# Normalisation shared between DVE and ACT, router logits with x stationary, and the two ends of the recurrent pipeline written out

### Which function is being tuned?

```python
xn = layernorm(x)                                  # no scale, no shift
# recurrent block on xn (HID 384, GHID 512)
u = rmsnorm(xn, gamma1) @ W_in.T ; gate, v = split(u)
v = causal_depthwise_conv(v, conv_w, conv_b)       # 4 taps
forget, inp = split(v @ W_gates.T + b_gates)
alpha = exp(-8 * softplus(forget_base) * sigmoid(forget))
h = linear_scan(alpha, sqrt(1 - alpha**2 + 1e-6) * sigmoid(inp) * v)
x2 = xn + (gelu(gate) * h) @ W_out.T
gate2, v2 = split(rmsnorm(x2, gamma2) @ W_grow.T)
s = x2 + (gelu(gate2) * v2) @ W_shrink.T
# mixture of experts on xn (8 experts, top 2)
top_vals, top_idx = top_k(xn @ router_w.T, 2) ; w = softmax(top_vals)
m = sum_k w[k] * (relu(xn @ w1[e_k])**2 @ w2[e_k])
out = x + s * silu(m)
```

### What was edited?

Three places are rewritten.

- First part: of a group's four quarters, two are normalised by DVE as before and two by ACT, as x * rstd + shift with a new small DVE operation for the shift. The logits are computed with the turned x as the stationary operand and the router's 8 columns moving, so that they arrive with tokens on partitions; the ACT copy and the four PE transposes that turned them are gone, and they are copied one group earlier. One more block of expert weights (five instead of four of 16) has its low half made by DVE instead of GpSimd.
- The decay rate is computed at the start of the expert part.
- Third part: the first period is written out in another order (weight sets go through six PSUM banks, the inputs and gates of batches 0 and 1 are interleaved, the scan of batch 0 and its output projection are drawn in). The last three periods are one written-out `drain`: the scan of the last batch L goes ahead of other work, tiles no longer needed hold the last batch's expert rows and x, the last product of batch L goes to four banks and is stored in quarters. M is the batch before L.

```diff
-        BY_DVE = 4
+        BY_DVE = 5
+        BY_DVE_Q = 2
...
+            def normalise(g, i, a, first):
+                j = a % 2
+                act.wait_ge(shift_ready, g + 1)
+                if not first:
+                    act.wait_ge(xn_stored[j], 16 * (AHEAD // 2 * i + a // 2))
+                    act.wait_ge(xT_psum, g - 1)
+                for q in range(BY_DVE_Q, GROUP):
+                    ins = act.activation(xn[:, j, q], xa[:, a, q], ACT.Identity, bias=shift[:, j, q:q + 1],
+                                         scale=rstd[:, j, q:q + 1])
+                ins.then_inc(xn_act, 1)
...
                         deviations(g + 1, (j + 1) % 2, first and j == 0)
+                        normalise(g + 1, i + (j + 1) // AHEAD, (j + 1) % AHEAD, first and j == 0)
                     act.wait_ge(xT_psum, g + 1)
...
-                    if not (first and j == 0):
-                        copy_logits(g - 1, (j + 1) % 2)
                     if first and j in (1, 2):
                         high_weights(j - 1, (w1_in, w2_in)[j - 1])
+                    if last and j >= 2:
+                        high_weights(j, late_in[j - 2])
...
-                for k in range(KD):
-                    mm = pe.matmul(pf_ps[0:E, j, 0:GC], rT[:, k], xT[:, j, k], start=(k == 0), stop=(k == KD - 1))
-                mm.then_inc(lgT_psum, 1)
-
-            def turn_logits(g, j):
+                room(pe, logits_copied, g - 1)
                 for q in range(GROUP):
-                    tr = pe.transpose(lg_ps[:, j, q * E:(q + 1) * E], lgT[:, j, q * P:(q + 1) * P], ident[0:E, 0:E])
-                tr.then_inc(lg_psum, 1)
+                    for k in range(KD):
+                        mm = pe.matmul(lg_ps[:, j, q * E:(q + 1) * E], xT[:, j, k, q * P:(q + 1) * P], rT[:, k],
+                                       start=(k == 0), stop=(k == KD - 1))
+                mm.then_inc(lg_psum, 1)
...
+                dve.scalar_tensor_tensor(shift[:, j], mv[:, j, :, 0], -1.0, rstd[:, j], ALU.mult,
+                                         ALU.mult).then_inc(shift_ready, 1)
...
-                for q in range(GROUP):
+                for q in range(BY_DVE_Q):
                     ins = dve.tensor_scalar(xn[:, j, q], xa[:, a, q], mv[:, j, q, 0:1], rstd[:, j, q:q + 1],
                                             ALU.subtract, ALU.mult)
...
             for n in range(RING):
                 step(n, n, 0)
+                if n in (1, 2, 3, 4, 5):
+                    rates_terms(((9,), (7,), (5,), (3,), (1,))[n - 1])
+                elif n == 6:
+                    rates_end()
...
+        def turned_weights(n):
+            return A_ps[:, n] if n < 4 else O_ps[:, n % 2]
...
+        def last_bank(q):
+            return (O_ps[:, 0], O_ps[:, 1], T_ps[:, 0], T_ps[:, 1])[q][:, 0:D]
...
-            for p in range(NB - 2, NB + 3):
+            for p in range(NB - 2, NB):
                 period(p, p % 2)
+            drain()
```

The new lists of PE (first period and drain) and the drain of DVE:

```diff
+            def drain():
+                s5(M)
+                s3(L)
+                s6(M, range(0, 3))
+                s4(L)
+                s6(M, [3])
+                s5(L)
+                at, cols, chunks = plan["shrink"]
+                for q in range(GROUP):
+                    for k in range(chunks):
+                        pe.wait_ge(gv_lo_ready, KG * L + k + 1)
...
+                        mm = product(last_bank(q), gv_hi[:, k, a], gv_lo[:, k, a],
+                                     w_hi[:, w], w_lo[:, w], k == 0, k == chunks - 1)
+                    mm.then_inc(last_mlp, 1)
...
             def first_period():
...
+                prepare(range(0, 6))
+                turn_x(0)
+                prepare([6])
...
+                for n in range(KV):
+                    input_chunk(0, n)
+                prepare([7])
+                turn_x(1)
...
+                input_chunk(1, 0)
...
+                gates_chunk(0)
...
+                input_chunk(1, 1)
+                gates_chunk(1)
...
+                prepare([12, 13])
...
+                s2(1, range(0, 4))
+                turn_x(2)
+                s2(1, range(4, 2 * KV))
+                s1(2, range(0, KV))
+                s3(0)
+                s4(0)
...
+            def drain():
+                low_x2_last(M, M)
+                add_mlp(M - 1, 1)
+                admit(L)
+                scan_last(0)
+                scan_last(1)
+                multiply(M, 0)
+                scan_last(2)
+                low_gv(M, 0)
+                gate_last(0)
+                multiply(M, 1)
+                gate_last(1)
+                gate_last(2)
+                low_gh(L)
+                multiply(M, 2)
...
+                scale_x2(L, x2_last)
+                weighed_sum(M, ya, yb)
+                low_x2_last(L, M + KD)
+                weighed_sum(L, ya_last, yb_last)
...
+                for q in range(GROUP):
+                    dve.wait_ge(last_mlp, q + 1)
+                    ch.link(dve.tensor_tensor(mix_last[:, q], last_bank(q), mix_last[:, q], ALU.mult))
+                    dve.tensor_tensor(mix_last[:, q], mix_last[:, q], x2_last[:, q], ALU.add).then_inc(last_ready, 1)
```

More of the change, by code:

```diff
@@ L1035, in run @@
                 period(0, 0)
-            for p in range(1, 4):
+                period(1, 1)
+            for p in range(2, 4):
                 period(p, p % 2)
@@ L1100, in tokens, with turn @@
                 return mm
-            def turn(src, done):
+            def turn(src, done, each=False):
                 for k in range(KD):
@@ L1173, in s4 @@
                     pe.wait_ge(x_lo_ready, min(b + 3, NB) if isinstance(b, int) else b + 3)
-                    turn(scaled, x2_turned)
+                    turn(scaled, x2_turned, each=isinstance(b, int) and b >= M)
             def s5(b):
@@ L1199, in s6 @@
                 pe.wait_ge(gv_lo_ready, KG * (b + 1))
-                for q in range(GROUP):
+                for q in qs:
                     if q % 2 == 0:
@@ L1233, in _ @@
[L1233 to L1239, removed]
+                if isinstance(p, int) and p == L:
+                    s6(p - 2, range(0, 3))
+                    s4(p - 1)
+                    s6(p - 2, [3])
+                else:
+                    s6(p - 2)
+                    s4(p - 1)
@@ L1315, in gates, with high_gh @@
                                    bias=t["b_gates"][:, m:m + 1]).then_inc(sig_done, 1)
-            def high_gh(b):
+            def high_gh(b, chunks=range(KV)):
                 if real(b):
-                    for c in range(KV):
+                    for c in chunks:
                         act.wait_ge(gh_ready, KV * b + c + 1)
@@ L1346, in prepare @@
                     act.wait_ge(w_turned, n + 1)
-                    act.activation(w_hi[:, n * 512:(n + 1) * 512], O_ps[:, n % 2], ACT.Copy).then_inc(w_hi_ready, 1)
-            def period(p, par):
[L1350 to L1356, removed]
+                    act.activation(w_hi[:, n * 512:(n + 1) * 512], turned_weights(n), ACT.Copy).then_inc(w_hi_ready, 1)
@@ new lines, in high_x2_last, with squares_last @@
+            def high_x2_last(b, turned):
+                room(act, grow_done, 2 * KG * b)
+                for k in range(KD):
+                    act.wait_ge(x2_turned, turned + k + 1)
+                    act.activation(x2T_hi[:, k], T_ps[:, k], ACT.Copy,
+                                   scale=t["gamma2"][:, k:k + 1]).then_inc(x2_hi_ready, 1)
+            def squares_last():
+                for q in range(GROUP):
+                    act.wait_ge(hawk_added, 2 * L + q // 2 + 1)
+                    ins = act.activation(scaled[:, q], x2_last[:, q], ACT.Square, accum_out=n2[:, q:q + 1])
+                ins.then_inc(n2_ready, 1)
@@ new lines, in weigh_last, with drain @@
+            def weigh_last():
+                act.wait_ge(y_in[0], 16 * GROUP * NB)
+                for q in range(GROUP):
+                    ins = act.activation(ya_last[:, q], ya_last[:, q], ACT.Copy, scale=t["wts"][:, 0, ds(GROUP * L + q, 1)])
+                ins.then_inc(ya_weighed, 1)
+            def drain():
+                high_x2_last(M, M)
+                root(L)
+                gelu(M, 0)
+                gelu(M, 1)
+                high_gv(M, 0)
+                high_gh(L, range(0, KV))
+                gelu(M, 2)
+                high_gv(M, 1)
+                gelu(M, 3)
+                high_gv(M, 2)
+                weigh_first(M)
+                high_gv(M, 3)
+                squares_last()
+                weigh_last()
+                high_x2_last(L, M + KD)
+                for b, dst, y in ((M, mix_before, ya), (L, mix_last, ya_last)):
+                    act.wait_ge(moe_ready, b + 1)
+                    act.wait_ge(gh_ready, KV * L)
+                    act.activation(dst[:], y[:], ACT.Sigmoid).then_inc(sg_ready, 1)
+                gelu(L, 0)
+                gelu(L, 1)
+                high_gv(L, 0)
+                gelu(L, 2)
+                high_gv(L, 1)
```

(99 more changed lines are left out.)

342 lines of the change are left out of this document (228 added, 114 removed).

### What does the profiler show before the change?

One profiled execution on the slowest core, in us unless ns is written; L12 is line 12 of the kernel. 1 busy time (PEld: TensorE's weight loads), 2 busy tenths in 40 slices (PEclk: granted clock), 3 DMA queues, 4 the chain that ended last, 5 costly groups with the idle time before them and its releaser, 6 DMA issues. The chain is left out here.

```text
span 1432.5 us, 27444 instructions
## 1 busy us (share of the span) xinstructions
PE 1281.6 (89%) x7522; PEld 1088.6 (76%) x7523; DVE 1069.7 (75%) x2269; ACT 850.4 (59%) x1721; POOL 380.7 (27%) x614
## 2 busy tenths in 40 slices
PE   5834599999999999997778999999999999999966
PEld 2402488888888888886567888888888888888865
DVE  7879656566665666564567898998899988898864
ACT  3549344444444444444477787777787777787743
POOL 1060533333333333310002221122221122221122
PEclk9965699999999999998889999999999999999998
DMA  7950152222222222211011122222122222121222
GB/s 235 293 177 0 56 166 89 73 70 73 73 73 70 73 73 73 70 56 52 30 45 37 37 85 68 85 89 64 55 82 68 84 88 60 57 82 55 70 74 74
DMA packets 95094, 115.80 MB, mean 81 GB/s; under 512 B 10808, under 2 KB 84288, under 8 KB 95040
## 3 DMA queue, kind: packets, MB, share of 16 engines
q1 hardware_dynamic: 82368, 80.52, 17.4%
q0 software_dynamic: 12672, 34.62, 8.3%
HBM read 80.50 MB, written 34.60 MB: 80 GB/s over the span
## 5 line engine op out<-in xcount | busy, mean ns | idle before, releaser
L795 ACT ACTIVATE h_hi<-hT_ps 128x256 fp32r<-128x256 f32 x272 | 89.8, 381 | 226.6 <-PE hT_ps L731 226.6
L836 DVE TENSOR_TENSOR h_lo<-hT_ps,h_hi 128x256 fp32r<-128x256 f32 x272 | 102.8, 419 | 109.9 <-ACT h_hi L795 109.9
L1660 POOL TENSOR_TENSOR r<-n,minus_half 128x4 f32<-128x4 f32 x16 | 16.7, 1045 | 579.8 <-ACT scaled L1355 579.8
L744 PE MATMUL y_ps<-w_hi,h_hi 128*128 x544 | 154.7, 284 | 1.1 <-DVE h_lo L836 1.0
L829 DVE TENSOR_TENSOR h<-h_ps,relu 128x512 f32<-128x512 f32 x136 | 94.0, 692 | 80.9 <-ACT relu L788 80.9
L746 PE MATMUL y_ps<-w_hi,h_lo 128*128 x544 | 153.6, 282 | 0.0
L745 PE MATMUL y_ps<-w_lo,h_hi 128*128 x544 | 153.5, 282 | 0.0
L1671 POOL DMA_INDIRECT shared<-y_rows,yidx x128 | 141.0, 1102 | 37.9 <-issue 37.9
L673 POOL DMA_INDIRECT xg<-xn_rows,idx x136 | 135.1, 994 | 22.1 <-issue 20.3
L1080 PE MATMUL A_ps<-v_hi,wa_hi 128*128 128x512 f32 x288 | 117.5, 408 | 14.4 <-DVE v_lo L1501 14.4
L720 PE MATMUL h_ps<-w_hi,x_hi 128*128 x272 | 110.2, 405 | 13.7 <-DVE h L829 12.5
(11 more groups left out here) (209 smaller groups left out, 3629.1 us busy)
## 6 DMA issues: line engine op xcount, KB each, us to landing
y_rows<-y_sb SPq DMA_DIRECT2D x136, 128.0 KB, 1.7
shared<-in_L_attn_x SPq DMA_DIRECT2D x32, 512.0 KB, 5.1
shared<-in_L_ffn_w SPq DMA_DIRECT2D x16, 512.0 KB, 5.0
xn_rows<-shared SPq DMA_DIRECT2D x16, 512.0 KB, 4.8
xn_t<-xn_rows SPq DMA_DIRECT2D x16, 512.0 KB, 5.5
shared<-xn_rows SPq DMA_DIRECT2D x16, 512.0 KB, 3.9
out<-shared SPq DMA_DIRECT2D x16, 512.0 KB, 4.5
xg<-xn_rows,idx POOLq DMA_INDIRECT x136, 2.8
```

Source lines behind the costliest of these rows:

```text
L744: pe.matmul(out, h_hi[:, n % 2, hs], w_hi[:, at], start=(k == 0), stop=False)
L836: dve.tensor_tensor(h_lo[:, n % 2, half], hT_ps[:, part, 0:H // 2], h_hi[:, n % 2, half].bitcast(F32), ALU.subtract).then_inc(h_lo_ready, 1)
```

### What were the times without the change?

| | us |
|---|---|
| median of 3 runs | 1432.34 (1430.78 to 1435.56) |
| the profiled execution | 1434.37 |
| its span | 1432.5 |
| PE / DVE / ACT / POOL busy | 1281.6 / 1069.7 / 850.4 / 380.7 |
| last logits of a group copied to SBUF | 81.56 |
| second part ends, first set of weights turned | 664.68 |
| DVE on the decay rate (25 small operations, one waiting for the other) | 705.24 to about 709.80 |
| stretch 780 to 1300, PE busy | 520.00 of 520.00 |
| stretches 1360:1380, 1380:1400, 1400:1420, 1420:1433, PE busy | 15.43, 12.54, 13.96, 5.88 |

### What happened to the run time?

The kernel now needs 1.4% less time.

| | before | after |
|---|---|---|
| median, us | 1432.39 (1430.78 to 1435.56) | 1412.55 (1409.19 to 1414.77) |
| the profiled execution | 1434.37 | 1409.19 |
| its span | 1432.5 | 1407.4 |

Four runs of each; the time after is 0.9857 of the time before, 95% interval 0.983 to 0.9883.

The account below looks back on a forecast made before the run. PE was taken to bound the kernel's middle (780 to 1300 us), unchanged, with gains only where PE waits. First part 5, start of the third 12 and end 13 us: 30 us less, 1402 us, range 1392 to 1414.

Parts of the forecast that it names:

- first term: First part: sharing the normalisation with ACT, quicker last logits and one more low-weight block on DVE give 5 us less.
- 12 from the start of the third: Start of third part: decay rate leaves and two batches interleaved fill PE's waits, 12 us less.
- 13 from the end: End: last batch's scan ahead, then mixing, weighed rows and storing by quarters, together 13 us less.
- DMA would set a group's pace at 3.4 us: First part: DVE needs about 3.1 us a group, DMA takes over at 3.4, about 2 us won over the groups.
- The rival, ACT in the group's cycle: First part: ACT lengthens each of 16 groups by 1 us, written-out lists win nothing, 1445 us; chance of slower 0.03.
- The low-weight block: First part: one more block of low weights on DVE gives about 1 us back.
- the half of its idle time that was forecast: Start of third part: interleaving two batches takes half of PE's idle time, 12 us less.
- the rate's 4.5 us on DVE: Start of third part: the decay rate, 4.5 us of DVE with weight sets waiting behind it, leaves this stretch.
- the cause given for the first 5: End: with the last batch's scan ahead of other work, its hawk sums are done 5 us sooner.
- the 5 and 8 of the forecast: End: 5 us from the scan ahead, 8 us from mixing, weighed rows and storing by quarters.

### Why was the prediction right in its range and wrong in its first term?

The prediction was 1402 us with a range of 1392 to 1414, against 1412.55 measured, near the upper edge: 30 us less were forecast, and 19.8 came. It rested on three terms: 5 us from the first part, 12 from the start of the third, 13 from the end. The last two held in size, the first had the wrong sign. That the time still fell inside the range was in part luck: the two ends gave 5.8 us more than priced, partly by mechanisms that the prediction didn't have. It gave "faster" a chance of 0.95 and "same" 0.02; where a change under 2% counts as the same, the measured 1.4% is "same", and so would have been the upper half of its own range.

**The main cause of the measured gain.** The two rewritten ends of the recurrent part: from the third part's beginning to the scan of batch 1 the kernel takes 101.5 instead of 117.6 us, and from the scan of batch 14 to the end 73.95 instead of 88.6, 30.8 us together in the profiled executions, while the 561 us between are the same to 0.01 us. With these two ends and the old first part, the kernel took 1403.09 us, 0.9788 of the time before (0.9752 to 0.9823).

**The first part, predicted 5 us faster, made the whole 9.5 us slower than that.** In the profiled executions the experts begin 5.3 us later than before. The step that failed was that DMA would set a group's pace at 3.4 us once DVE had less to do, with the new form of the logits priced at nothing on PE. The trace shows PE busy for 40.00 of 40 us between 40 and 80, 5.0 us a group, and the last logits at 93.30 instead of 81.56 us. The logits, written as 8 matmuls with 8 moving columns, are 16 passes, and each first loads 128 columns of x. All of it ran slowly: the eight transposes, unchanged by the edit, took 1.95 us instead of 1.09, the logits 3.42. This was the lower of the clock's two levels, 1.2 GHz instead of 2.4: in the kernel before, the same transposes took 1.97 us where the granted clock is printed as 0.50. The profile of after prints 1.00 there, but it also prints 1.00 beside f16 matmuls that take the same 0.61 us in the kernel before at a granted clock of 0.50.
The Trainium skill, "TensorE: Matmul & The Clock Gate", Part 1, says that activity releases the throttle. This trace does not agree as it stands: PE is shown busy for 77.00 of 77 us, from 16 to 93, and stayed at the lower level; the measurement decides. In the HAM trace caveats of Part 1, the Trainium skill says that the recorded clock events have been seen to be unreliable. This trace agrees, by the f16 matmuls just named. The Trainium skill, same title, section "LDWEIGHTS (loading the stationary operand)", has a load's time set by the stationary columns. No run here varies these; 8 moving columns after each load left a pass at 0.21 us (3.42 over 16), and 128 moving columns at 0.21 as well (3.41 over 16) while the clock was low.

What shows that it was the clock: with the router's 8 columns padded by zeros to 128, all loads kept and more columns moved, the kernel took 1394.45 us, 18.1 less than the full change. Its transposes fell to 1.09 us, its logits to about 2.0, a group to 3.5, and the DMA share rose to 0.99, the pace that the prediction had named. With the router stationary again, as before, and ACT's normalisation kept, it took 1396.04. So the loss is that of the new form of the logits with 8 columns moving, and not of the form as such: padded, it had the lowest median of all that was run. Why the clock stays low with 8 columns moving and rises with 128 stays open.

**The rival, ACT in the group's cycle, is out.** It gave 1445 us, through 1 us more a group and ends that win nothing (16 times 1 us on 1432 would be 1448). A group did take 1.4 us longer, but not for that: with ACT's work in place and the old logits a group took 3.5 us. And the ends won 30.8 us.

**The low-weight block was priced rightly (1.2 us against 1), and something beside it was missed.** At the end of the first part 6.4 of the 11.7 lost us come back. Before, five small operations of DVE on the slots took 8.7 us, because GpSimd ran ten subtractions of 2.31 us next to them; after, with one block moved to DVE and three high halves made by ACT before the last logits, GpSimd was done at 109.07, ahead of the slots at 109.82, and the same five operations took 1.05. With the first part put back they took 8.7 again. The Trainium skill, "SBUF — State Buffer", section "SBUF: two separate sides", calls the port pair that DVE and GpSimd share an "exclusive lock", held for a whole instruction. The trace agrees: each of the four delayed operations ended 0.1 us behind an end of one of GpSimd's subtractions, and the fifth, which began behind the last of them, took 0.21 us.
This is also where the first part could win. With the old logits, ACT's half of the normalisation and the new sharing of the weights, the experts began at 152.19 us, 8.6 before those of the old kernel; the logits were only 3.2 us ahead, and the rest came at the slots. With the padded columns the experts began at 146.65, 14.1 before them.

**Start of the third part: 12 us predicted, 16.2 measured.** PE's waits filled by the other batch's work were the larger part: with the same 402 matmuls PE idles 16.7 us in this stage instead of 27.3, so 10.5 us, less than the half of its idle time that was forecast. The other 5.6 us are PE's busy time, 84.75 instead of 90.38 us at a mean granted clock of 0.93 instead of 0.86, which the prediction didn't count. With the old order and the decay rate out of the stage it took 115.1 us, at a clock of 0.84: the order does nearly all, and the rate's 4.5 us on DVE gave at most 2.5, which one execution cannot tell from nothing.

**End: 13 us predicted, 14.6 measured, but not by the cause given for the first 5.** The operation that waits for the last batch's inverse root starts 46.4 instead of 52.6 us after the scan of batch 14, and from it to the end it takes 27.6 instead of 36.0 us: 6.2 and 8.5 us, against the 5 and 8 of the forecast. The row of the kernel before for this is

```profile
1396.48 1.16 DVE L1642 TENSOR_SCALAR scaled<-shared,r 128x256 f32<-128x256 f32 x4 [1.50 <-POOL r L1660]
```

and in after the same operation starts at 1379.83. The earlier scan was to give the 5. It did bring the last projection forward by 4.2 us, but with the scan back in its old place the stage took 74.83 instead of 73.95 us, a difference within the spread of kernels with this same ending (73.5 to 75.3). DVE waited 5.67 us for an inverse root on GpSimd, which stood behind eight gathers in its list. With the root moved between the gathers the stage took 70.70 us. So almost all of the 14.6 us comes from the rest of the new list: mixing of the batch before between the last products, the rows weighed early, and four stores by quarters. Which of these gives how much wasn't tried, nor what the earlier scan is worth with the root moved.

**From the terms to the total.** The profiled executions differ by 25.1 us, the medians by 19.8. Runs of the same code spread over 5 to 8 us; the kernel with only the last scan's place changed came 4.8 us later to a point up to which it is identical, and the start of the third part was 3 of them (104.5 against 101.5 us, at a granted clock of 0.89 against 0.93 in this stage). A gain of 3 us at that place in one execution is therefore no finding.

### What carries over to other kernels?

When a small float32 matmul has its operands swapped, count the weight loads and look at the clock they run under: 4 passes with 512 columns and a cheap turning back became 16 loads that moved 8 columns each, and PE stayed at its low clock under them while the profile showed it fully busy. Padding the moving side to 128 columns cured it here, and was 18.1 us faster. Operations that are the same in both kernels, here the transposes, serve as a clock where the clock column is in doubt. When one engine's work is brought forward, follow it to the engine that releases the next step: 2.5 of the scan's 4.2 us were lost behind eight gathers in GpSimd's list. Keep DVE's casts and integer operations clear of long GpSimd work on a serial stretch, where moving the work itself matters less than where it ends. And compare the same work on both sides: fixed windows hold other work once an earlier stage has shifted, and kernels that share a stage tell how far it varies by itself.

### What did the runs show that was not expected?

- PE busy without a gap from 16 to 93 us stayed at the lower level of its clock with 8 moving columns a load; with 128, it rose behind the first group (passes of the logits 3.41 us for 16 at 15.81, 1.95 at 19.93), and moving sixteen times the columns made the kernel 18.1 us faster.
- At the low level a pass with 8 and one with 128 moving columns cost the same, 0.21 us, so the padding cost nothing even there.
- The clock column printed 1.00 from the start in the kernel after, though the f16 matmuls at 155.17, the unchanged transposes and the experts' matmuls up to 171.96 took the times of the lower level.
- GpSimd's subtractions delayed casts and integer scalar operations of 128x128 values: 1.64 to 2.38 us instead of 0.23, while float32 operations that read one input from PSUM, and reductions, beside the same subtractions took the same 0.69 us. Which of these differences matters wasn't tried.
- One inverse root of 1.05 us, moved by three places in GpSimd's list, was worth 3.25 us at the end.
